# SiLU-up products kept in PSUM, their lower halves formed on VectorE, additions of the first FFN's sums on GpSimd, and four banks for gate and up

**Trace summary.** The page is one execution under the profiler, slowest core; times in us unless marked ns, Lnnn a source line. Parts: engine busy times, 40 slices in busy tenths (PEclk is TensorE's granted clock), DMA queues, the critical chain, the costliest instruction groups (busy, mean ns, idle before and its releaser), DMA issues.

```text
span 905.0 us, 10964 instructions
## 1 busy us (share of the span) xinstructions
PE 862.5 (95%) x3984; PEld 409.3 (45%) x3984; DVE 581.1 (64%) x854; ACT 489.5 (54%) x614; POOL 380.3 (42%) x219
## 2 busy tenths in 40 slices
PE   7999999879999989999999999979899999999996
PEld 4556444334444434444455544424344444444442
DVE  1477968989989978998847767767721411321155
ACT  4778788657886778578624445777620322023110
POOL 0554546656576756485660103757520221022000
PEclk9999999999999999999999999989999999999998
DMA  9950812314132132411500000322110111000111
GB/s 346 416 243 1 318 31 57 69 36 104 43 88 56 64 91 67 114 33 38 129 1 1 1 1 15 65 56 56 33 32 1 24 24 47 0 1 1 47 49 45
DMA packets 83717, 64.29 MB, mean 71 GB/s; under 512 B 75216, under 2 KB 75984, under 8 KB 80848
## 3 DMA queue, kind: packets, MB, share of 16 engines
q1 hardware_dynamic: 83088, 62.56, 23.5%
q10 hardware_dynamic: 576, 1.05, 0.4%
HBM read 41.31 MB, written 4.19 MB: 50 GB/s over the span
## 4 chain that ended last, share of the span: by engine, by line
PE 62%; DVE 17%; issue 5%; ACT 5%; DVEq 5%; POOL 4%; DMA 1%; SPq 1%; ACTq 0%; POOLq 0%
PE bank L1027 13%; PE bank L1020 13%; PE bank L1110 13%; DVE big L1310 6%; PE bank L1084 5%; PE bank L903 5%; DVEq L1311 4%; PE bank L936 3%; DVE sring L1298 3%; PE bank L915 3%; PE bank L978 3%; PE bank L955 3%; POOL attn L568 2%; PE bank L947 1%; ACT x_nat L661 1%
## 5 line engine op out<-in xcount | busy, mean ns | idle before, releaser
L1027 PE MATMUL bank<-x_reg,big 128*128 128x512 f16 x1040 | 248.0, 386 | 13.5 <-ACT sring L723 13.5
L1020 PE MATMUL bank<-x_reg,big 128*128 128x512 f16 x1040 | 242.6, 380 | 9.4 <-DVE sring L1298 9.4
L1027 PEld LDWEIGHTS bank<-x_reg,big 128*128 128x128 fp8e4 (+1 forms) x1040 | 102.2, 99 | 142.3 <-ACT sring L723 19.5
L1298 DVE SCALAR_TENSOR_TENSOR sring<-bank,u_sc,sring 128x512 f32<-128x512 f32 x108 | 80.2, 742 | 133.0 <-PE bank L1027 100.9
L1020 PEld LDWEIGHTS bank<-x_reg,big 128*128 128x128 fp8e4 (+1 forms) x1040 | 101.3, 98 | 136.6 <-DVE sring L1298 11.1
L541 POOL TENSOR_TENSOR attn<-sring,attn 128x512 f16<-128x512 f32 x64 | 114.1, 1783 | 113.0 <-ACT attn L733 109.2
L1084 PE MATMUL bank<-big,attn 128*128 128x512 fp8e4 x512 | 121.0, 379 | 3.5 <-DVE x_reg L1386 3.1
L723 ACT ACTIVATE sring<-bank,g_sc 128x512 f32<-128x512 f32 x108 | 73.1, 677 | 89.5 <-PE bank L1020 89.4
L604 POOL TENSOR_TENSOR attn<-sring,attn 128x512 f16<-128x512 f32 x24 | 34.9, 1453 | 144.6 <-ACT attn L751 144.6
L1310 DVE TENSOR_TENSOR big<-big,attn 128x1408 f32<-128x1408 f32 x42 | 89.3, 2126 | 0.8
L568 POOL TENSOR_SCALAR attn<-big 128x1408 uint8<-128x1408 f32 x36 | 72.8, 2021 | 22.1 <-ACT attn L710 12.5
(11 more groups left out here) (144 smaller groups left out, 1051.9 us busy)
## 6 DMA issues: line engine op xcount, KB each, us to landing
big<-w_in SPq DMA_DIRECT2D x24, 704.0 KB, 4.4
big<-gate_T_in SPq DMA_DIRECT2D x4, 1024.0 KB, 11.9
big<-up_T_in SPq DMA_DIRECT2D x4, 1024.0 KB, 21.6
x_nat<-x_nat_in SPq DMA_DIRECT2D x4, 1024.0 KB, 21.9
big<-down_T_in SPq DMA_DIRECT2D x4, 1024.0 KB, 19.5
x_reg<-x_T_in SPq DMA_DIRECT2D x3, 1024.0 KB, 19.8
out<-x_nat SPq DMA_DIRECT2D x3, 1024.0 KB, 3.9
x_reg<-x_T_in ACTq DMA_DIRECT2D x4, 256.0 KB, 6.0
```

Of the source, the lines that this page charges most:

```text
L1020: m = pe.matmul(gate_ps(n)[:, :], w, x, start=(i == 0), stop=(i == len(ops[0]) - 1))
L1027: m = pe.matmul(up_ps(n)[:, :], w, x, start=(i == 0), stop=(i == len(ops[1]) - 1))
L1298: STT(out=sring[:, n % 2, :], in0=up_ps(n)[:, :], scalar=sc, in1=sring[:, n % 2, :], op0=ALU.mult, op1=ALU.mult).then_inc(f.h, 1)
```

**Timings so far.**

- time, median of 3: 906.79 us (906.17 to 907.25)
- profiled execution: its time, its span: 906.81 us, 905.0 us
- granted TensorE clock, mean of the span: 0.99
- TensorE busy: 862.5 us (95%)
- VectorE busy: 581.1 us (64%)
- ScalarE busy: 489.5 us (54%)
- GpSimd busy: 380.3 us (42%)

**Computes.**

```python
x = L0_attn_x
x = _layernorm(x + _L0_attn_ref(x, L0_attn_Wqkv, L0_attn_bqkv, L0_attn_Wo, L0_attn_bo), axis=-1)
x = _layernorm(x + _L0_ffn_ref(x, L0_ffn_gate_w, ..., L0_ffn_down_scale), axis=-1)
x = _layernorm(x + _L1_attn_ref(x, L1_attn_Wqkv, L1_attn_bqkv, L1_attn_Wo, L1_attn_bo), axis=-1)
x = _layernorm(x + _L1_ffn_ref(x, L1_ffn_w1, L1_ffn_w2, L1_ffn_w3), axis=-1)
# FFN of layer 0                          # FFN of layer 1
gate = _bitlinear(x, gate_w, gate_scale)  # gate = einsum('bsd,hd->bsh', x, nf4(w1))
up = _bitlinear(x, up_w, up_scale)        # up = einsum('bsd,hd->bsh', x, nf4(w2))
hidden = silu(gate) * up                  # h = silu(gate) * up
out = _bitlinear(hidden, down_w, ...)     # out = einsum('bsh,dh->bsd', h, nf4(w3))
# _bitlinear: thr = mean(|w|) * 0.7; wq = sign(w) * (|w| > thr); x @ (wq * scale).T
# nf4: per block of 64, w / max|w| goes to the nearest of 16 levels, times max|w|
```

**Patch.**

- The product of SiLU and up is written back to the up's PSUM bank instead of to SBUF; ScalarE makes the upper half from there, and VectorE, not GpSimd, subtracts it to make the lower half (`hidden_lo`). In VectorE's order this comes behind the quantizing steps of the tile in FFN 0, and behind the first of them in FFN 1.
- Gate and up take turns in four banks of X. A gate now waits for the SiLU of two tiles before, an up for the lower half of two tiles before; a SiLU waits for the product of two tiles before instead of its lower half.
- GpSimd, not VectorE, adds the first FFN's scaled sums to x for batches 0 to 2 (the last batch stays on VectorE).
- The small matmuls that spread row maxima and row scales over the partitions use banks of Y (the sums' banks) instead of the fourth bank of X, at the start of a batch; some small steps move to other tiles.
- The last 128-row tile is projected, scaled, added, measured and stored in two halves of 256 columns, and its reciprocal root takes fewer steps.

```diff
         def gate_ps(n):
-            return X[(2 * n) % 3]
+            return X[(2 * n) % 4]
 
         def up_ps(n):
-            return X[(2 * n + 1) % 3]
+            return X[(2 * n + 1) % 4]
+
+        def last_ps(h):
+
+            return (Y[TT - 1], gate_ps(N1 - 1))[h][:, 0:256]
...
-            for t in range(TT):
+            for t in range(TT - 1):
                 sp.wait_ge(ln_last, t + 1)
                 sp.dma_start(io["out"][B - 1][:, t, :], x_tile(B - 1, t)).then_inc(s_out, 16)
-            sp.wait_ge(s_out, 16 * (B - 1 + TT))
+            for h in range(2):
+                sp.wait_ge(ln_last, TT + h)
+                sp.dma_start(io["out"][B - 1][:, TT - 1, 256 * h:256 * h + 256],
+                             x_tile(B - 1, TT - 1)[:, 256 * h:256 * h + 256]).then_inc(s_out, 16)
+            sp.wait_ge(s_out, 16 * (B + TT))
...
-            def lo0(n):
-                pool.wait_ge(ff[0].hi, n + 1)
-                pool.tensor_tensor(lring[n % 3], sring[:, n % 2, :], hring[n % 3],
-                                   ALU.subtract).then_inc(ff[0].lo, 1)
+            def add_x(b, tiles):
+
+                if b:
+                    pool.wait_ge(x_lo_st, TT * (X_NUM[b] + 1))
+                else:
+                    pool.wait_ge(at[0].xlo, KT)
+                for t in tiles:
+                    pool.wait_ge(ff[0].y_rd, TT * b + t + 1)
+                    pool.tensor_tensor(x_tile(b, t), x_tile(b, t), xs[b][:, t * H:(t + 1) * H], ALU.add).then_inc(p_add, 1)
...
-            for n in range(N0):
+
+            pool.wait_ge(ff[0].hi, 2)
+            for n in range(1, N0):
                 b, j = divmod(n, NT0)
-                if n:
-                    whole_at(0, n + 1)
-                lo0(n)
-                if n:
-                    stripes_at(0, n)
+                whole_at(0, n + 1)
+                if b and j in (2, 3):
+                    add_x(b - 1, (2 * j - 4, 2 * j - 3))
+                stripes_at(0, n)
...
-            def lo1(n):
-                hi, lo = hidden1(n // NT1, n % NT1)
-                pool.wait_ge(ff[1].hi, n + 1)
-                pool.tensor_tensor(lo, sring[:, n % 2, :], hi, ALU.subtract).then_inc(ff[1].lo, 1)
-
+
+            pool.wait_ge(ff[1].hi, 3)
             for n in range(N1):
-                lo1(n)
                 whole_at(1, n + 1)
                 stripes_at(1, n)
...
                 act.wait_ge(f.g_mm, n + 1)
-                wait(act, f.lo, n - 1)
+                wait(act, f.h, n - 1)
                 act.activation(sring[:, n % 2, :], gate_ps(n)[:, :], ACT.Silu, scale=sc).then_inc(f.silu, 1)
...
                 wait(act, f.d_mm, n - 2)
-                act.activation(hring[n % 3], sring[:, n % 2, :], ACT.Copy).then_inc(f.hi, 1)
+                act.activation(hring[n % 3], up_ps(n)[:, :], ACT.Copy).then_inc(f.hi, 1)
...
-                act.activation(hidden1(b, j)[0], sring[:, n % 2, :], ACT.Copy).then_inc(f.hi, 1)
+                act.activation(hidden1(b, j)[0], up_ps(n)[:, :], ACT.Copy).then_inc(f.hi, 1)
...
-                if n == 8:
-                    normalize(11, B - 1, range(TT))
+                if LAST_X_AT <= n < LAST_X_AT + TT:
+                    normalize(11, B - 1, (n - LAST_X_AT,))
...
-                if n == 0:
-                    pe.wait_ge(a.exp, 4 * (B - 1) + 1)
-                elif n == 1:
-                    pe.wait_ge(a.exp, 4 * (B - 1) + 3)
+                if n < 2:
+                    pe.wait_ge(a.exp, 4 * (B - 1) + 2 * n + 1)
                 else:
-                    pe.wait_ge(f.h, n - 1)
+                    pe.wait_ge(f.silu, n - 1)
                 for i, (w, x) in enumerate(ops[0]):
                     m = pe.matmul(gate_ps(n)[:, :], w, x, start=(i == 0), stop=(i == len(ops[0]) - 1))
                 m.then_inc(f.g_mm, 1)
-                if n == 0:
-                    pe.wait_ge(a.exp, 4 * (B - 1) + 2)
+                if n < 2:
+                    pe.wait_ge(a.exp, 4 * (B - 1) + 2 * n + 2)
                 else:
-                    pe.wait_ge(f.silu, n)
+                    pe.wait_ge(f.lo, n - 1)
                 for i, (w, x) in enumerate(ops[1]):
                     m = pe.matmul(up_ps(n)[:, :], w, x, start=(i == 0), stop=(i == len(ops[1]) - 1))
                 m.then_inc(f.u_mm, 1)
...
             def max_row(k):
 
-                if k == 0:
-                    pe.wait_ge(at[0].exp, 4 * B)
-                else:
-                    pe.wait_ge(v_max, k)
                 pe.wait_ge(v_mdiag, k + 2)
-                pe.matmul(t_ps[:, 0:P], ones[:, :], mdiag[k + 1], start=True, stop=True).then_inc(t_max, 1)
+                pe.matmul(Y[3][:, 0:P], ones[:, :], mdiag[k + 1], start=True, stop=True).then_inc(t_max, 1)
 
             def scale_rows():
-                pe.wait_ge(at[1].exp, 4 * B)
                 pe.wait_ge(v_diag, 1)
+                pe.wait_ge(at[1].y_rd, 4 * (B - 1) + 1)
                 for t in range(2):
-                    m = pe.matmul(t_ps[:, t * P:(t + 1) * P], ones[:, :], diag3[:, t * P:(t + 1) * P], start=True, stop=True)
+                    m = pe.matmul(Y[0][:, t * P:(t + 1) * P], ones[:, :], diag3[:, t * P:(t + 1) * P], start=True, stop=True)
                 m.then_inc(r_mm, 1)
...
                 elif j == 0:
                     pe.wait_ge(f.y_rd, 4 * b)
+                    if b < 3:
+                        max_row(b - 1)
                 pe.wait_ge(f.lo, n + 1)
                 for part, ring in enumerate((hring, lring)):
                     for t in range(TT):
+                        if j == 0 and b in (1, 2) and part == 0 and t == 3:
+                            pe.wait_ge(v_max, b)
                         m = pe.matmul(Y[t][:, :], ring[n % 3][:, t * P:(t + 1) * P], td[:, j, :],
                                       start=(j == 0 and part == 0), stop=(j == NT0 - 1 and part == 1))
                 m.then_inc(f.d_mm, 1)
...
+            def down1_halves():
+
+                f, b, t = ff[1], B - 1, TT - 1
+                pe.wait_ge(f.y_rd, 4 * (b - 1) + t + 1)
+                pe.wait_ge(f.silu, N1)
+                for h in range(2):
+                    for j in range(NT1):
+                        rows = P if j < NT1 - 1 else LASTROWS
+                        for part, (hp, wp) in enumerate(down1_ops(b, j)):
+                            m = pe.matmul(last_ps(h), hp[0:rows, t * P:(t + 1) * P], wp[0:rows, j, h * 256:h * 256 + 256],
                                           start=(j == 0 and part == 0), stop=(j == NT1 - 1 and part == 2))
                     m.then_inc(f.d_mm, 1)
...
                 dve.wait_ge(f.u_mm, n + 1)
                 dve.wait_ge(f.silu, n + 1)
-                STT(out=sring[:, n % 2, :], in0=up_ps(n)[:, :], scalar=sc, in1=sring[:, n % 2, :], op0=ALU.mult,
+                STT(out=up_ps(n)[:, :], in0=up_ps(n)[:, :], scalar=sc, in1=sring[:, n % 2, :], op0=ALU.mult,
                     op1=ALU.mult).then_inc(f.h, 1)
+
+            def hidden_lo(l, n):
+                f = ff[l]
+                dve.wait_ge(f.hi, n + 1)
+                hi, lo = (hring[n % 3], lring[n % 3]) if l == 0 else hidden1(n // NT1, n % NT1)
+                TTo(lo, up_ps(n)[:, :], hi, ALU.subtract).then_inc(f.lo, 1)
 
             def steps(which):
                 for m in which:
...
+            hidden_lo(0, 0)
             y_evac(0, 3)
+            hidden_lo(0, 1)
             layernorm(3, 3)
 
             for n in range(2, N0):
                 b, j = divmod(n, NT0)
+                if n == NT0 + 2:
+                    max_read(0, fac[:, 9:10])
+                if n == 2 * NT0 + 2:
+                    max_read(1, fac[:, 5:6])
                 silu_up(0, n)
                 if b >= 1 and j == 1:
                     scale_y(b - 1)
-                if b >= 1 and j in (2, 3):
-                    add_x(b - 1, (2 * j - 4, 2 * j - 3))
                 lower(0, n - 1)
                 steps(steps_at(0, n - 1))
+                hidden_lo(0, n)
                 if b >= 1 and j == 5:
                     wait(dve, ln, 4 * (2 + b))
+                    dve.wait_ge(p_add, TT * b)
                     ln_stats(3 + b, b - 1, (0, 1))
                 if b >= 1 and j == 6:
...
-                if n == MAXROW_AT[1] + 1:
-                    max_read(1, fac[:, 5:6])
-                if n == 30:
+                if n == 2 * NT0 + 3:
                     wqkv1_scale()
...
                     layernorm_stats(7 + b, b - 1)
             silu_up(1, 1)
+            hidden_lo(1, 0)
             rsqrt(10, slice(0, TT)).then_inc(ln_st, 1)
             y_evac(1, B - 1)
+            hidden_lo(1, 1)
             layernorm(11, B - 1)
...
 
+            def root(t):
+
+
+                var, y, z, _ = (nv[:, 1, k, t:t + 1] for k in range(4))
+                TS(var, mv[:, 1, t, 1:2], EPS, None, ALU.add)
+                dve.drain()
+                TS(y.bitcast(I32), var.bitcast(I32), -0.5, ROOT_BITS, ALU.mult, ALU.add)
+                dve.drain()
```

(119 more changed lines are left out.)

**Forecast.** TensorE was taken to set the time over most of the span, stopping only for banks. Taking off 10 us of waits, about 2 us of slow clock and 2 us at the end, together 14 us, gave 893 us, range 884 to 906.

**After the run.** The kernel needs nearly the same time, 0.48% more.

The changed kernel takes 910.4 us, median of 6 runs (909.82 to 912.54), beside 906.51 us for the kernel before on the same chip: ratio 1.0048, 95% interval 1.0035 to 1.0061. It is slower by half a per cent; the forecast was 893 us.

What follows compares the result with a forecast made beforehand.

Steps and rivals of the forecast that it cites:

- the end: Last tile in two halves: first half's scaling, addition and statistics overlap second half's matmuls, with three short steps fewer; 2 us.
- Its delays reach TensorE later.: Feed-forward layers: VectorE gets slightly fuller, but four banks loosen TensorE's waits for SiLU and product; 10 of 22.9 us off.
- VectorE's balance: Quantizing stretches: lower halves add about 76 us to VectorE; against that, sixteen additions leave and others get some 30 us faster.
- Sixteen additions to x: Additions to x expected to leave VectorE, set against the about 76 us that the lower halves add.
- The relief from a quieter GpSimd: VectorE's 84 additions of 128x1408 were to fall from 2126 ns to nearer 1.7 us, some 30 us back.
- the sum: Whole kernel: 10 us of waits, about 2 us of slow clock and 2 us at the end, together 14 us.
- the clock: TensorE's slow clock after stalls, 0.94 of full speed in the second stretch, was to give about 2 us back.
- The strongest way to the other side: Quantizing stretches: VectorE saturates, up waits for lower halves behind additions; waits grow 10 us, to about 915 us; slower 0.17.
- the quantizing stretches: 150 to 400 and 580 to 660 us, weights being quantized; VectorE busy 224.6 of 250 and 59.0 of 80 us.

**Why the prediction was wrong: the second FFN and the end went its way, the first FFN did not.**

**The main cause of the measured outcome.** The kernel became slower by 0.48% because the first FFN grew by 12.7 us, more than the second FFN (-8.5 us) and the end (-1.3 us) gave. Two parts of the change did that, both through the queue of VectorE, which was already busy for 313 of that stage's 354 us. The larger is the subtraction that forms the lower halves: 64 of them at 0.69 us. With these back on GpSimd alone the stage fell from 366.9 to 359.5 us and the kernel from 1.0048 to 0.9954 of the time before. With them left on VectorE, in the same place and behind the same waits, but cut to 64 of 512 columns, the stage fell to 360.9 us and the kernel to 0.9961, so their time costs by itself. That their place costs nothing beside it is not shown: TensorE's longest wait for a lower half was 6.4 us in the changed kernel and still 6.4 us with 64 columns, while with the lower halves on GpSimd no wait of the stage was over 2.9 us. The other part is that the four row maxima of the third weight were drawn together, from tiles 38, 42, 46 and 50 to 39, 42, 45 and 47, where tile 39 is that of a norm's root and tile 45 one with two quantizing steps, and that the last one's load was put one tile ahead instead of three, and VectorE waited 2.5 us for it. With the maxima on 40, 42, 46 and 50, their loads moved along and nothing else changed, the stage fell to 363.1 us and the kernel to 0.9977. With both repaired it was 352.4 us, against 354.2 us before the change, and the kernel ran at 0.9873 (0.9851 to 0.9896) of the time before.

**"Its delays reach TensorE later."** This was the step that failed. The prediction saw that VectorE would get fuller, held that four banks would soften it, and so took 10 us off the 22.9 us of waits for the SiLU and the product. Where VectorE lacked time the waits grew instead. In the first FFN they went from 13.0 us (5.2 for the SiLU, 4.4 for the product, 3.1 for the scaled sums, 0.3 for a lower half) to 22.9 us (21.8 for lower halves, 1.1 for the scaled sums); over the whole kernel the 22.9 us for the SiLU and the product became 31.0 us for lower halves. Freeing the up's bank sooner, with the products in SBUF, moved the waits to the down matmuls (23.1 us) and made the kernel slower still, at 1.0125 of before, but it also gave VectorE more work, since each subtraction took 1050 ns from SBUF instead of 691. Bringing the lower half forward in the queue gave nothing (1.0043, where the changed kernel took 1.0048). No run put three banks back.

**VectorE's balance: one term right, one at double its size.** A lower half was priced at 692 ns and took 691; the 108 of them come to 74.6 us, near the 76 us forecast. Sixteen additions to x were to leave VectorE, but twelve did (11.2 us less), as those of the last batch stay. The relief from a quieter GpSimd was put at 30 us over 84 additions of 128 x 1408 elements; they took 163.4 us instead of 178.3, a relief of 14.9 us. VectorE ended at 611.7 us instead of 581.1. GpSimd lost 154 us of work, but its other operations on the stripes still ran beside VectorE's: in the trace a 128 x 4 operation of VectorE, 164 ns at the median, once took 2.56 us beside a GpSimd multiplication of 2.55 us. The Trainium skill, "SBUF — State Buffer", section "SBUF: two separate sides", says that of a VectorE instruction with two SBUF inputs and a GpSimd instruction that reads SBUF, the one that starts first gets a shared port pair for its whole length and the other blocks until then; the trace agrees with it, with those 2.56 us.

**The moved small steps were not in the sum.** The change moved row maxima and their loads by a few tiles, and the prediction gave them no term. In VectorE's queue at 327 to 338 us after the change, the root of a norm (one of its short steps stretched to 2.56 us) and a row maximum of 1.61 us stand in front of one product, and TensorE waits 3.38 us. At 379 us VectorE stands still for 2.55 us until the load of another row maximum is there. Spreading the maxima took 7.1 per mille off the kernel's time with the lower halves on VectorE (1.0048 to 0.9977) and 8.1 with them on GpSimd (0.9954 to 0.9873).

**The second FFN and the end.** Here the direction was right, though not by the sizes of the sum. In the quantizing part of the second FFN VectorE was at 86 of 123 us, the waits for the SiLU and the product vanished, and the part shortened by 8.5 us. But 9.2 us of waits for lower halves came in their place: TensorE's idle time fell by 3.9 us, from 13.2 to 9.3, and the other 4.6 us came from the clock, which rose from a granted 0.96 to 1.00 where the sum had 2 us for that. No run takes the changes in this stage apart; that VectorE had room there is argued from its busy share. In the seven kernels that share this stage's code it took 114.7 to 116.6 us. The end was put at 2 us and gave 1.3: the time from the last matmul to the end went from 8.1 to 6.8 us.

**The strongest way to the other side** was named: VectorE saturates, the up waits for lower halves queued behind additions, 10 us more of waits. In the first FFN the waits did grow by 9.9 us. What was missed is that the two FFNs differ: the balance was drawn up once for "the quantizing stretches", while VectorE stood at 88% in one and at 70% in the other.

**What stays open.** The additions to x on GpSimd, the small matmuls in the sums' banks, the fourth bank and the other small steps that moved have no run of their own. How much of the row maxima's cost is the late load and how much the crowded tiles is not parted, nor what the lower half's place in the queue costs beside its time.

**What to carry to other kernels.**

Before moving work onto an engine, read its busy share in each stage that the move touches, not over the span: where VectorE was at 88%, 0.69 us per tile cost some 6 us of the stage; where it stood at 70%, the stage became shorter in spite of them, though the next engine waited 9.2 us for their results. More buffers did not make up for the lack of time in the full stage; the wait only changed its name. And small steps moved along are a term of the sum: list, for each tile, what stands in the in-order queue in front of the result that the next engine needs, and how far ahead of a step its load stands.

**What the runs showed of the hardware that was not expected.**

The same VectorE subtraction of 128 x 512 elements took 681 to 694 ns from PSUM in every one of its 108 instances, and 679 to 2959 ns (median 692, mean 1050) with its first operand in SBUF instead, beside a GpSimd that was busy 35% of the first FFN in both kernels. In that stage 23 of the 64 subtractions from PSUM ran beside a GpSimd instruction, and none of them took over 693 ns. Of the 64 from SBUF 21 ran beside one and took up to 2959 ns, and the other 43 took 693 ns at most. So in these traces GpSimd did not hold up this operation where one operand came from PSUM. The Trainium skill, "SBUF — State Buffer", section "SBUF: two separate sides", has a VectorE instruction contend with GpSimd when it has two SBUF inputs or runs in a two-port mode; the trace agrees for the two inputs, with those two ranges.

A long stall can cost after it ends, too. Behind a wait of 6.38 us the next eight matmuls of the changed kernel took 3.60 us instead of 1.89 us, at a granted clock of 0.50, the lower of its two levels (1.2 instead of 2.4 GHz); behind a wait of 2.69 us shortly before, eight took 1.90 us. In the timeline of TensorE (the wait stands in brackets):

```profile
169.49 1.90 PE L1041 MATMUL bank<-x_reg,big 128*128 128x512 f16 x8 [2.69 <-DVE attn L1335]
172.95 1.89 PE L1034 MATMUL bank<-x_reg,big 128*128 128x512 f16 x8
181.22 3.60 PE L1041 MATMUL bank<-x_reg,big 128*128 128x512 f16 x8 [6.38 <-DVE attn L1335]
```

Over the first FFN TensorE's busy time rose from 341.0 to 344.0 us for the same 1557 matmuls, at a mean granted clock of 0.98 instead of 1.00: 3.0 us of the 12.7 us.
